# Attention scores from float32r halves in row-tiled pairs, with the numerators' causal mask moved to GpSimd

## The chip, the cores and the metric

One core of a Trainium2 chip runs the whole program. The metric is the device time of one execution in microseconds (us).

## The reference

Eight sequences of 1024 tokens with 256 channels pass through two attention blocks and a mixture of four experts. The first attention is unusual: numerator and denominator come from different scores, the numerator from rotated queries and keys and only up to the diagonal, the denominator from unrotated ones over all 1024 keys:

```
attn_num = exp(einsum('bhqd,bhkd->bhqk', q_rot, k_rot) / 4)
attn_den = sum(exp(einsum('bhqd,bhkd->bhqk', q, k) / 4), axis=-1, keepdims=True)
attn = where(causal == 0, 0, attn_num / attn_den)
y = attn @ v;   x = x + y @ w_out.T + b_out
```

The second attention is an ordinary causal softmax with 16 heads of 16 channels, whose keys and values come from a latent of 128 channels; its maxima are computed. Then each token is sent to the expert of its largest gate logit (hidden size 1024, relu).

## The kernel before

**Score operands.** A float32 head has 16 channels. So that scores from bfloat16 matmuls keep float32's accuracy, each query and key is split in three bfloat16 parts (`PARTS = 3`): VectorE's `split` items do cast, subtract, cast, subtract (L968 to L972). Six products of parts (`TERMS`) are stacked along the contraction: 6 x 16 = 96 rows a head (`STACK`). The parts go to DRAM (`head_parts`, L506) and come back stacked in `plain` (unrotated) and `turned` (rotated) for four heads at a time (`load_stack`, nine loads of 128 to 384 KB for both sides, L465). In the second attention three more rows carry the negated row maximum, also in three parts, against rows of ones.

**Work of a sequence.** 16 heads are four groups of four. A group has 12 steps (`STEPS`): four key blocks for queries 0 to 511, eight for 512 to 1023, and a step covers `w` = 128 to 512 queries of one block of 128 keys. Steps 0 to 3 and 8 to 11 are diagonal. An item `num` computes scores of a step in one or two PSUM slots (L726), adds -1e30 above the diagonal by a further matmul of an identity with a mask (L730), and ScalarE writes exp of it to `prob`, which has two buffers (L830). `pv` (L770) multiplies with the values, four heads in four column tiles of 32 of the array, in float32. `den` items of the first attention (L738) fill a slot with 1024 scores of one head and 128 queries; ScalarE takes exp and the sum (L837). `max` items of the second attention (L752, mask L755) fill a slot that VectorE reduces (L1068); `mx` transposes the maxima and `maxrow` brings them to `turned` by way of DRAM.

**Order.** One list of items is written out by hand (`attention`, `project_first`, `project_second`, `finish`), and each engine walks through it in that order. Three slots of two PSUM banks (`SLOTS = 3`) are given out round robin to all score, projection and transpose items; TensorE waits until a slot is drained. The `pv` of a step stands in the next step, behind its first `num`. One pass of the loop (7 passes) does the first attention of one sequence, with the second block's projections and the last sequence's finish beside it, and then the second attention with the next sequence's projections beside it. A start stage does one first attention and an end stage one second attention, then come the experts. GpSimd has two kinds of items here: `proj` (a multiply with the cosine table, L868) and `residual` (adds the bias to the reloaded x, L857, after a load by SyncE, L486).

Of the kernel before, what the change touches and what calls it, by code (L numbers as in the profile page):

```python
# [13 lines left out]
P = 128  # L14
D = 256
HEADS, HD = 16, 16
# [9 lines left out]
PARTS = 3  # L26

TERMS = [(0, 0), (1, 0), (2, 0), (0, 1), (1, 1), (0, 2)]
STACK = len(TERMS) * HD
# [9 lines left out]
F32 = mybir.dt.float32  # L39
I32 = mybir.dt.int32  # L40
# [91 lines left out]
def attention(a, q, beside):  # L132
# [12 lines left out]
    for s in range(NALL):  # L145
# [28 lines left out]
def maxima(g, q, at):  # L174

    blocks = ([(j, qb) for j in range(0, GROUP, 2) for qb in range(TT // 2)]
              + [(j, qb) for j in range(GROUP) for qb in range(TT // 2, TT)])
    return ([(at + n // 4, ("max", 1, g, j, qb, q)) for n, (j, qb) in enumerate(blocks)]
            + [(at + 5, ("mx", 1, g, q)), (at + 5, ("maxrow", g, q))])
# [49 lines left out]

class Plan:  # L230
# [4 lines left out]
    def __init__(self, items):  # L235
# [5 lines left out]
        self.slot = number(lambda x: x[0] in self.USE_SLOT)  # L241
# [18 lines left out]
        for x in items:  # L260
            if x[0] == "group":
                count[x[2] % 2] += 18 if x[1] == 0 else 9
                self.stacked[x[1:]] = count[x[2] % 2]
# [27 lines left out]
def build_sequences(nc, x, wqkv, wout, bout, norms, wq, wdkv, wuk, wuv, wo, lnp, gate, gate_b,  # L291
                    cos, sin, perm, ident_f, ident_b, mask_b, rows, chosen):

    scratch = nc.dram_tensor("head_parts", (6, HEADS, PARTS, HD, T), BF16, kind="Internal").ap()
    max_scratch = nc.dram_tensor("max_parts", (2, PARTS, GROUP, T), BF16, kind="Internal").ap()

    with ExitStack() as ctx:
# [3 lines left out]
        def sem(name):  # L301
# [22 lines left out]
        mask_sb = sb("mask_sb", [P, 2, P], BF16)  # L324
# [13 lines left out]
        rest = sb("rest", [P, T])  # L338
        parts = sb("parts", [P, 2, PARTS, T], BF16)
        vs = [sb(f"vs{a}", [P, TT, HEADS, HD + 1]) for a in range(2)]  # L340
        plain = sb("plain", [P, 2, 2, GROUP * T], BF16)
        turned = sb("turned", [P, 2, 2, GROUP * T], BF16)
        x_plain = plain[:, 0, 0, :].bitcast(F32).rearrange("p (t d) -> p t d", t=TT)
# [10 lines left out]
        mrow = sb("mrow", [GROUP * TT, 2, P])  # L354
        mpart = sb("mpart", [GROUP * TT, PARTS, P], BF16)
# [7 lines left out]
        ones_written = sem("ones_written")  # L363
        slot_filled = [sem(f"slot_filled{i}") for i in range(SLOTS)]
# [23 lines left out]
                    max_split, max_out, rows_out] + slot_filled + slot_drained + parts_out + stack_in + max_in)  # L388
# [6 lines left out]
        with nc.Block(no_gpsimd_drain=True) as block:  # L395
            @block.sync
            def _(sp):
                for dst, src in consts:
                    sp.dma_start(dst[:], src).then_inc(s_const, 16)
                sp.wait_ge(s_const, 16 * len(consts))  # L400

# [13 lines left out]
            def _(pool):  # L415

                for par in range(2):
                    nc.gpsimd.memset(turned[STACK:STACK + PARTS, par, 1, :], 1.0).then_inc(ones_written, 1)
                pool.wait_ge(ones_written, 2)

        def run(items, b, starts=False):
# [6 lines left out]
            xin = xs if starts else x_plain  # L428
# [25 lines left out]
            with nc.Block(no_gpsimd_drain=True) as block:  # L454

                @block.sync
                def _(sp):
                    def load_stack(dst, row, g, side, par):

                        h0 = GROUP * g  # L460
                        at = 0
                        for term in ([[0, 1, 2], [0, 1], [0]] if side == 0 else [[0], [0], [0], [1], [1], [2]]):
                            n = len(term) * HD
                            src = scratch[row, h0:h0 + GROUP, term[0]:term[-1] + 1].rearrange("h t d n -> (t d) h n")
                            sp.dma_start(dst[at:at + n, :].rearrange("p (h n) -> p h n", h=GROUP),  # L465
                                         src).then_inc(stack_in[par], 16)
# [1050 lines left out]
```

## Time and profile before

| what | value |
|---|---|
| median of three runs | 4740.36 us (4738.74 to 12269.93) |
| span of the profiled execution | 4740.0 us |
| start stage | up to about 345 us |
| seven passes of the loop | 345 to 3645 us |
| end stage | 3645 to 4015 us |
| experts | 4015 to 4740 us |
| TensorE busy | 3735.1 us (79%) |
| ScalarE busy | 2394.6 us (51%) |
| VectorE busy | 2234.8 us (47%) |
| GpSimd busy | 407.4 us (9%) |

PE is TensorE's matmuls, PEld its weight loads, DVE VectorE, ACT ScalarE, POOL GpSimd, SP SyncE; SPq are DMAs as they are issued. The end of a matmul is modelled: matmuls overlap in the rows, so the distance between two starts is what one costs. The times in brackets behind a row are idle time of the engine ahead of it and what ended it. The profiled execution's own time is its span.

### The profile page before, as it was taken

The page shows a single profiled execution, that of the slowest core. Times are in us where ns is not written, and L with a number is a line of the kernel's source. Part 1 is how long each engine was busy: PE and PEld are TensorE (multiplying, and loading weights), DVE is VectorE, ACT ScalarE, POOL GpSimd, SP SyncE. Part 2 cuts the span into 40 slices and gives each one's busy share as a digit, 9 for nine tenths or more (in the row PEclk, how much of TensorE's full clock was granted, in tenths as well). Part 3 has the DMA queues.
Part 4 walks back from the last instruction along what each step waited for, and adds up shares of the span by engine and source line. Part 5 has one row for each costly group of instructions (what it writes and reads, how often), then busy time and mean ns, then how long its engine had stood idle before and what let it go on. Part 6 is the DMA issues. An engine that isn't in the chain of part 4 may idle for free. (4 is left out here: it accounts for less than half of the span.)

```text
span 4740.0 us, 58354 instructions
## 1 busy us (share of the span) xinstructions
PE 3735.1 (79%) x21740; PEld 1782.1 (38%) x21741; DVE 2234.8 (47%) x3777; ACT 2394.6 (51%) x3653; POOL 407.4 (9%) x290
## 2 busy tenths in 40 slices
PE   4878887888788778877887788778877576198889
PEld 2223333433343333333333343334333333176556
DVE  4433565356535643564356435643565554022222
ACT  1868743874487448744874487448733032011111
POOL 1000000000000000000000000000000100522222
PEclk8989998999899989998999899989998788599999
DMA  5434224322532253224322531343133221211111
GB/s 126 94 81 84 60 53 107 79 59 54 116 76 52 63 113 70 52 59 110 75 54 63 109 79 46 68 108 81 47 70 78 55 42 50 85 44 46 39 42 39
DMA packets 195793, 335.04 MB, mean 71 GB/s; under 512 B 30926, under 2 KB 67919, under 8 KB 194272
## 3 DMA queue, kind: packets, MB, share of 16 engines
q1 hardware_dynamic: 184768, 305.12, 29.0%
q0 software_dynamic: 10752, 26.26, 1.8%
q8 instruction: 174, 2.85, 0.3%
q14 instruction: 99, 0.81, 0.1%
HBM read 221.27 MB, written 110.58 MB: 70 GB/s over the span
## 5 line engine op out<-in xcount | busy, mean ns | idle before, releaser
L830 ACT ACTIVATE prob<-slot 128x1024 f32<-128x1024 f32 (+2 forms) x1280 | 1183.5, 938 | 1376.6 <-PE slot L730 894.8
L837 ACT ACTIVATE slot<-slot 128x1024 f32<-128x1024 f32 x1024 | 1044.9, 1021 | 80.2 <-PE slot L738 80.2
L726 PE MATMUL slot<-turned 99*128 99x512 bf16 (+6 forms) x3072 | 803.5, 337 | 296.0 <-issue 89.3
L1068 DVE TENSOR_REDUCE maxes<-slot 128x1 f32<-128x768 f32 (+7 forms) x768 | 704.0, 954 | 316.9 <-PE slot L755 313.7
L738 PE MATMUL slot<-plain 96*128 96x512 bf16 x2048 | 626.6, 398 | 123.9 <-ACT slot L837 67.3
L770 PE MATMUL o_bank<-prob,vs 128*17 128x512 f32 (+3 forms) x6144 | 678.5, 516 | 19.0 <-ACT o_sb L848 8.7
L752 PE MATMUL slot<-turned 96*128 96x512 bf16 (+3 forms) x1536 | 425.7, 357 | 218.7 <-DMA turned<-head_parts 137.3
L726 PEld LDWEIGHTS slot<-turned 96*128 96x128 bf16 (+1 forms) x3072 | 280.8, 100 | 745.1 <-issue 262.9
L730 PE MATMUL slot<-mask_sb,idb 128*128 128x128 bf16 x2048 | 402.6, 225 | 0.0
L868 POOL TENSOR_TENSOR tmp<-tmp,table_sb 128x1024 f32<-128x1024 f32 x68 | 166.4, 2447 | 2647.3 <-ACT tmp L813 1638.3
L752 PEld LDWEIGHTS slot<-turned 96*128 96x128 bf16 x1536 | 133.0, 105 | 509.3 <-DVE maxes L1068 164.3
L738 PEld LDWEIGHTS slot<-plain 96*128 96x128 bf16 x2048 | 152.2, 100 | 448.2 <-ACT slot L837 182.4
L1404 ACT ACTIVATE hst<-ht_ps 128x1024 f32<-128x1024 f32 x68 | 69.6, 1024 | 443.2 <-PE ht_ps L1356 443.2
L1346 PE MATMUL h_ps<-w_sb,xgt 128*128 x544 | 253.4, 610 | 0.0
L1365 PE MATMUL y_ps<-w_sb,hst 128*128 x1088 | 246.2, 379 | 4.8 <-ACT hst L1404 4.8
L1417 DVE TENSOR_TENSOR hs<-h_ps,b_sb 128x1024 f32<-128x1024 f32 x68 | 83.3, 1224 | 344.9 <-PE h_ps L1346 344.9
L755 PE MATMUL slot<-mask_sb,idb 128*128 128x128 bf16 x1024 | 241.6, 244 | 0.0
L968 DVE CAST parts<-tmp 128x1024 bf16<-128x1024 f32 x104 | 105.2, 1011 | 275.8 <-ACT tmp L813 161.7
L1365 PEld LDWEIGHTS y_ps<-w_sb,hst 128*128 128x128 f32 x1088 | 206.4, 190 | 60.8 <-issue 36.2
L730 PEld LDWEIGHTS slot<-mask_sb,idb 128*128 128x128 bf16 x2048 | 206.5, 101 | 25.6 <-issue 17.5
L770 PEld LDWEIGHTS o_bank<-prob,vs 128*17 128x17 f32 x6144 | 104.4, 96 | 268.6 <-issue 220.4
L837 ACT ACTIVATION_READ_ACCUMULATOR slot<-slot 128x1 f32 x1024 | 198.1, 193 | 0.0
(143 smaller groups left out, 3575.0 us busy)
## 6 DMA issues: line engine op xcount, KB each, us to landing
head_parts<-parts SPq DMA_DIRECT2D x312, 256.0 KB
turned<-head_parts SPq DMA_DIRECT2D x455, 128.0 KB, 7.7
plain<-head_parts SPq DMA_DIRECT2D x231, 128.0 KB, 6.9
turned<-head_parts SPq DMA_DIRECT2D x65, 384.0 KB, 5.9
turned<-head_parts SPq DMA_DIRECT2D x65, 256.0 KB, 5.7
plain<-head_parts SPq DMA_DIRECT2D x33, 384.0 KB, 4.7
xs<-in_x SPq DMA_DIRECT2D x10, 1024.0 KB, 17.5
rows<-xn SPq DMA_DIRECT2D x9, 1024.0 KB, 4.3
```

Of the source, the lines that this page charges most:

```text
L726: last = nc.tensor.matmul(dst, head(turned, g % 2, 1, j, rows_)[:, kb * P:(kb + 1) * P], head(turned, g % 2, 0, j, rows_)[:, lo:lo + w], s ...
L730: last = nc.tensor.matmul(dst[:, 0:P], idb[:], mask_sb[:, 0, :], start=False, stop=True)
L738: last = nc.tensor.matmul(slot[:, cols], head(plain, g % 2, 0, j, STACK)[:, qb * P:(qb + 1) * P], head(plain, g % 2, 1, j, STACK)[:, cols] ...
L752: nc.tensor.matmul(slot[:, k * HALF + at:k * HALF + end], lhs, head(turned, g % 2, 1, j + k, STACK)[:, at:end], start=True, stop=end < w)
L755: last = nc.tensor.matmul(slot[:, k * HALF + w - P:k * HALF + w], idb[:], mask_sb[:, 1, :], start=False, stop=True)
L770: last = nc.tensor.matmul(o_bank[32 * j:32 * j + HD + 1, lo - half * HALF:HALF], vs[a][:, kb, GROUP * g + j, :], prob[:, plan.pv[item] % 2 ...
L830: nc.scalar.activation(dst.rearrange("p (h n) -> p h n", h=heads)[:, :, 0:w], slot[:].rearrange("p (h n) -> p h n", h=heads)[:, :, 0:w], A ...
L837: nc.scalar.activation(slot[:], slot[:], ACT.Exp, scale=SCALE, accum_out=sums[:, qb, h:h + 1]).then_inc(drained(item), 1)
L868: nc.gpsimd.tensor_tensor(cosq, qs[n % 2], table_sb[:, 0, :], ALU.mult).then_inc(cos_done, 1)
L1068: nc.vector.reduce_max(maxes[:].rearrange("p (j t) -> p j t", t=TT)[:, j:j + heads, qb], slot[:].rearrange("p (h n) -> p h n", h=heads)[:, ...
L1346: last = nc.tensor.matmul(h_ps[:, half * HALF:(half + 1) * HALF], xgt[:, k % 2, c * P:(c + 1) * P], w.rearrange("p e n -> p (e n)"), start ...
L1365: last = nc.tensor.matmul(y_ps[k % 2][:, 0:D], hst[:, k % 2, c, :], w.rearrange("p e n -> p (e n)"), start=c == 0, stop=c == HC - 1)
```

## The change

- Each query and key is split in two float32r parts (`PARTS = 2`): one copy and one subtraction on VectorE. Stacks have 4 x 16 = 64 rows in the first attention and 3 x 16 = 48, with 2 rows for the maximum, in the second. A head takes 64 array rows (`SIDE`), and heads 2r and 2r+1 stand beside each other in rows 0 to 63 and 64 to 127 of the same columns. Their matmuls carry the tile positions (0, 0) and (64, 0), follow each other and write to different PSUM banks.
- `den` items become pairs of heads that take two slots each, and so do `max` items of more than 512 keys; `max` items up to 512 keys stay in one slot. ScalarE and VectorE drain one slot after the other, as before.
- The numerators' mask matmuls are dropped. On each diagonal step GpSimd overwrites the upper triangle of the four heads' first 128 columns of `prob` with zeros, after both exponentials, and `pv` waits for it. The maxima keep their mask matmuls.
- Loads: ten for a stack pair of `plain` or `turned`, rows of 4 KB instead of 2 KB; the rows of ones come from DRAM. x is loaded to a part of `tmp` instead of `plain`.

```diff
-PARTS = 3
-TERMS = [(0, 0), (1, 0), (2, 0), (0, 1), (1, 1), (0, 2)]
-STACK = len(TERMS) * HD
+PARTS = 2
+STACKS = [[[(0, 2, 0), (0, 2, 32)], [(0, 2, 0), (1, 1, 32), (0, 1, 48)]],
+          [[(0, 2, 0), (0, 1, 32)], [(0, 1, 0), (0, 2, 16)]]]
+ROWS = [4 * HD, 3 * HD]
+SIDE = 64
+PAIRS = GROUP // 2
...
-            per = 16 // (4 * half + 4)
+            per = 8 // (4 * half + 4)
             at = per * (i - 4 * half)
-            dens = [("den", a, g, n % GROUP, 4 * half + n // GROUP, q) for n in range(at, at + per)]
-            early = per if i == NSTEP - 1 else per // 2
+            dens = [("den", a, g, n % PAIRS, 4 * half + n // PAIRS, q) for n in range(at, at + per)]
+            early = per if i == NSTEP - 1 else (per + 1) // 2
...
+    blocks = [(pr, qb) for pr in range(PAIRS) for qb in range(TT)]
+    return ([(at + n // 3, ("max", 1, g, pr, qb, q)) for n, (pr, qb) in enumerate(blocks)]
...
+def slot_keys(item):
+    if item[0] == "den" or (item[0] == "max" and item[4] >= TT // 2):
+        return [item[:-1] + (m, item[-1]) for m in range(2)]
+    return [item]
...
-                                last = nc.tensor.matmul(
-                                    dst, head(turned, g % 2, 1, j, rows_)[:, kb * P:(kb + 1) * P],
-                                    head(turned, g % 2, 0, j, rows_)[:, lo:lo + w], start=True, stop=not diagonal)
-                                if diagonal:
-                                    last = nc.tensor.matmul(dst[:, 0:P], idb[:], mask_sb[:, 0, :],
-                                                            start=False, stop=True)
+                                at = k % 2 * HALF + k // 2 * (HALF // 2)
+                                last = scores(slot[:, at:at + w], j,
+                                              head(turned, g % 2, 1, j, rows_)[:, kb * P:(kb + 1) * P],
+                                              head(turned, g % 2, 0, j, rows_)[:, lo:lo + w])
...
+                            if diagonal(s):
+                                pe.wait_ge(masked, plan.masked[("num", a, s, SCORE_SLOTS[i] - 1, q)] + 1)
...
+                        elif item in plan.masked:
+                            a, s = item[1:3]
+                            for k in range(SCORE_SLOTS[s % NSTEP]):
+                                wait_drained(pool, ("num", a, s, k, q))
+                            n = plan.pv[("pv", a, s, q)]
+                            block_ = prob[:, n % 2, :].rearrange("p (h n) -> p h n", h=GROUP)[:, :, 0:P]
+                            nc.gpsimd.affine_select(block_, block_, [[0, GROUP], [1, P]], ALU.is_ge, 0.0, base=0,
+                                                    channel_multiplier=-1).then_inc(masked, 1)
...
                             link(nc.vector.tensor_copy(parts[:, par, 0, :], src))
-                            link(nc.vector.tensor_tensor(rest[:], src, parts[:, par, 0, :], ALU.subtract))
                         else:
-                            link(nc.vector.tensor_copy(parts[:, par, 1, :], rest[:]))
-                            nc.vector.tensor_tensor(parts[:, par, 2, :], rest[:], parts[:, par, 1, :],
+                            nc.vector.tensor_tensor(parts[:, par, 1, :], src, parts[:, par, 0, :].bitcast(F32),
                                                     ALU.subtract).then_inc(split_done, 1)
```

## Rows read from the trace of the kernel before

**Rows 1.** Windows: us, then busy us of each engine, granted clock, DMA share, GB/s

```profile
90.00:344.00 254.00, 208.72 (x1112) 74.24 (x1112) 101.98 (x131) 200.51 (x336) 16.62 (x6) 0.94 0.46 96
820.00:1077.00 257.00, 227.51 (x1330) 97.86 (x1331) 117.36 (x241) 202.84 (x336) 13.91 (x5) 0.95 0.34 72
1077.00:1283.00 206.00, 159.77 (x1077) 70.79 (x1074) 131.92 (x182) 84.24 (x96) 9.93 (x4) 0.92 0.34 80
...
3800.00:4014.00 214.00, 152.63 (x1094) 71.92 (x1092) 104.00 (x173) 76.60 (x88) 0.00 (x0) 0.86 0.16 37
4015.00:4740.00 725.00, 558.90 (x2316) 385.92 (x2316) 143.85 (x239) 105.68 (x204) 197.72 (x208) 0.89 0.16 52
```

**Rows 2.** Waits of ScalarE from 820 to 1077: us, times, longest

```profile
ACT prob L830 <- PE slot L730: 36.2, 16, 17.6
ACT prob L830 <- PE slot L726: 23.4, 16, 3.6
ACT slot L837 <- PE slot L738: 8.9, 11, 1.7
```

**Rows 3.** Timeline of ScalarE, first attention: start us, us

```profile
2278.60 1.02 ACT L830 ACTIVATE prob<-slot 128x1024 f32<-128x1024 f32 x1
2279.50 1.03 ACT L837 ACTIVATE slot<-slot 128x1024 f32<-128x1024 f32 x1
...
2280.53 1.03 ACT L830 ACTIVATE prob<-slot 128x1024 f32<-128x1024 f32 x1
```

**Rows 4.** Timeline of TensorE: two steps, a mask, the gate

```profile
2218.70 0.23 PE L726 MATMUL slot<-turned 99*128 99x128 bf16 x1
2218.76 0.22 PE L730 MATMUL slot<-mask_sb,idb 128*128 128x128 bf16 x1
...
2276.33 1.05 PE L770 MATMUL o_bank<-prob,vs 128*17 128x512 f32 x8
2277.32 0.60 PE L726 MATMUL slot<-turned 96*128 96x512 bf16 x2
...
2279.68 0.60 PE L738 MATMUL slot<-plain 96*128 96x512 bf16 x2 [0.31 <-ACT prob L830]
2280.21 1.05 PE L770 MATMUL o_bank<-prob,vs 128*17 128x512 f32 x8
...
2294.28 3.63 PE L699 MATMUL slot<-gate_sb,xt 128*128 128x4 f32 x32
```

**Rows 5.** Timeline of VectorE, end stage: first reduction and transposed maxima of a group

```profile
3870.47 0.43 DVE L1068 TENSOR_REDUCE maxes<-slot 128x2 f32<-128x256 f32 x1 [5.29 <-PE slot L755]
...
3898.19 0.28 DVE L1077 TENSOR_SCALAR mrow<-t_bank 32x128 f32<-32x128 f32 x1 [0.38 <-PE t_bank L791]
```

**Rows 6.** Waits of TensorE in a second attention, 2493 to 2702

```profile
PE slot L752 <- DMA turned<-head_parts: 15.8, 3, 6.9
```

**Rows 7.** Timeline of TensorE, end of a second attention

```profile
2214.18 1.05 PE L770 MATMUL o_bank<-prob,vs 128*17 128x512 f32 x8
...
2220.08 0.41 PE L770 MATMUL o_bank<-prob,vs 128*17 128x128 f32 x8 [0.19 <-ACT prob L830]
```

**Rows 8.** Lines of GpSimd's multiply and the splits: duration ns min/median/max, first and last start

```profile
L868 POOL TENSOR_TENSOR tmp<-tmp,table_sb x68: 2337/2351/2867, 34.6 to 3784.4; 128x1024 f32<-128x1024 f32 x68
...
L968 DVE CAST parts<-tmp x104: 693/694/2896, 34.5 to 3793.6; 128x1024 bf16<-128x1024 f32 x104
L969 DVE TENSOR_TENSOR rest<-tmp,parts x104: 1224/1226/3269, 35.3 to 3794.3; 128x1024 f32<-128x1024 f32 x104
```

**Rows 9.** Timeline around the residual's load, steps 12 to 16

```profile
2301.37 5.11 SPq L465 DMA_DIRECT2D plain<-head_parts  x9
...
2310.91 0.41 SPq L486 DMA_DIRECT2D xs<-in_x  x1
...
2320.93 0.63 PE L770 MATMUL o_bank<-prob,vs 128*17 128x256 f32 x8
...
2329.31 4.52 POOL L857 TENSOR_TENSOR xs<-xs,bout_sb 128x2048 f32<-128x2048 f32 x1 [122.64 <-DMA xs<-in_x]
```

More of the change, by code:

```diff
@@ L39 @@
 F32 = mybir.dt.float32
+F32R = mybir.dt.float32r
 I32 = mybir.dt.int32
@@ L736, in _ @@
+                            keys = slot_keys(item)
+                            pair = [take(key) for key in keys]
                             for half in range(2):
                                 cols = slice(half * HALF, (half + 1) * HALF)
-                                last = nc.tensor.matmul(slot[:, cols], head(plain, g % 2, 0, j, STACK)[:, qb * P:(qb + 1) * P],
-                                                        head(plain, g % 2, 1, j, STACK)[:, cols], start=True, stop=True)
-                            give(item, last)
+                                for m in range(2):
+                                    last = scores(pair[m][:, cols], m,
+                                                  head(plain, g % 2, 0, 2 * pr + m, ROWS[0])[:, qb * P:(qb + 1) * P],
+                                                  head(plain, g % 2, 1, 2 * pr + m, ROWS[0])[:, cols])
+                                    if half == 1:
+                                        give(keys[m], last)
@@ L741, in _ @@
                         elif kind == "max":
-                            g, j, qb = item[2:5]
-                            if j == 0 and qb == 0:
+                            g, pr, qb = item[2:5]
+                            if pr == 0 and qb == 0:
                                 pe.wait_ge(stack_in[g % 2], 16 * plan.stacked[(1, g, q)])
-                            slot = take(item)
+                            keys = slot_keys(item)
+                            slots_ = [take(key) for key in keys]
@@ L757, in _ @@
-                            give(item, last)
+                            dst = [slots_[m] if len(keys) == 2 else slots_[0][:, m * HALF:(m + 1) * HALF] for m in range(2)]
+                            for at in range(0, w, HALF):
+                                end = min(at + HALF, w)
+                                for m in range(2):
+                                    nc.tensor.matmul(dst[m][:, at:end],
+                                                     head(turned, g % 2, 0, 2 * pr + m, ROWS[1])[:, qb * P:(qb + 1) * P],
+                                                     head(turned, g % 2, 1, 2 * pr + m, ROWS[1])[:, at:end],
+                                                     start=True, stop=end < w, tile_position=(SIDE * m, 0))
@@ L758, in _ @@
+                            for m in range(2):
+                                last = nc.tensor.matmul(dst[m][:, w - P:w], idb[:], mask_sb[:], start=False, stop=True)
+                                if m < len(keys) - 1:
+                                    give(keys[m], last)
+                            give(keys[-1], last)
                         elif kind == "pv":
```

170 lines of the change are left out of this document (87 added, 83 removed).

## The prediction

> **What bounds the kernel now.** I read the windows first [rows 1]. A pass of the loop has two halves: the first attention (257 us) and the second (206 us). The expert stage (725 us) shares no code with the change. In the first attention ScalarE is busy 202.84 of 257 us and TensorE 227.51, but a busy TensorE counts matmuls up to their modelled ends, and these overlap. So the second view is the waits of ScalarE there [rows 2]: 36.2 + 23.4 + 8.9 = 68.5 us, all for TensorE's scores; 17.6 us of it is the one wait at the loop's edge. About 51 us per pass is what a lighter TensorE could give back; the remaining 203 us are ScalarE's own. Third, the order of time: exponentials follow each other every 0.90 us (numerator) and 1.03 us (denominator, up to the next) [rows 3], so an undisturbed step of the second half with 512 queries lasts 2 x 0.90 + 2 x 1.03 = 3.87 us, and TensorE's prob-times-values matmuls come 3.88 us apart, at 2276.33 and 2280.21 [rows 4]. There ScalarE is the bound. It runs dry only where a projection, a gate or a transpose stands in TensorE's order: the gate's 32 matmuls take 3.63 us [rows 4].
>
> In the second attention nobody is full: TensorE 159.77, VectorE 131.92, ScalarE 84.24 of 206 us [rows 1]. The end stage runs the same attention without the next sequence's projections, and there the cycle can be seen bare. In three of its four groups 27.7 us, from the first maximum at 3870.5 to the maxima's transpose at 3898.2, are VectorE draining maxima [rows 5]. TensorE waits for the group's loads ahead of it, 15.8 us in three groups [rows 6]. The other steps last about as long as TensorE's own matmuls: at a group's end, from 2214.18 to 2220.49, the last four take 6.3 us [rows 7].
>
> **The change, part by part.**
>
> 1. *Scores in pairs.* Now a 512-column score matmul costs some 0.22 us (two take 0.60 with a tail of 0.16) and a mask matmul 0.06 [rows 4]. No row shows a float32r matmul or two row tiles. Bounds: the prob-times-values matmuls sit in four column tiles, in float32, eight instructions in 1.05 us [rows 4]; a 512-column pass at 2.4 GHz alone is 0.21, so 4 heads x 4 passes of it would be 3.4 us one after another, and tiles do run beside each other. Float32 is issued as two instructions of two passes each; float32r has one part on either side, so I take one pass, 0.21 us, for both heads together. The weights then are 4 bytes wide: the gate's matmuls, of 4 columns, are spaced by them, 3.63 / 32 = 0.11 us [rows 4]. A pair loads two, 0.22 us, so it costs 0.22 us however narrow. Ends: 0.22 us a pair; 0.43 if the tiles take turns; 0.86 with two passes as well. I take 0.22, nearest to the tiles' row.
>  In the first attention of one sequence: denominators 256 x 0.218 = 56 us become 128 x 0.22 = 28; numerators 192 matmuls with 73,728 columns, 31 us, become 96 pairs, 21; their 128 masks, 7.7 us, go. That is 45 us less. Against it, a switch between tilings: where the tiling changes, before and after prob-times-values, the next matmul starts when 0.07 us of the last are left (2277.32 against 2277.38, 2280.21 against 2280.28 [rows 4]), where others start at 0.16; so 0.1 us a switch. Some 60 new switches, 6 us; 39 remain.
>  The Trainium skill, "TensorEngine Tiling (Array Packing)", Key Properties, speaks against the change here: changing the tiling mode, not just the tile, drains the engine. The drain that the rows show is only this 0.1 us. If each new switch of both attentions also cost the 0.16 us tail once more, the sum would be some 15 us a pass worse; the row's 0.1 us stands in the sum.
>  What does it give? A step of 3.88 us now has some 0.9 us free on TensorE, afterwards 1.7. A long item gives ScalarE back the 0.8 us between; some 18 steps of the first attention hold one. **-14 us** a pass (0 to -25: the upper end is half of the 51 us). ScalarE's own time is unchanged. A pair takes two of the three slots, but while TensorE fills it (0.7 us with latency) ScalarE has a 0.90 us numerator in the third: nothing, where the pair costs 0.22; at 0.43 it no longer fits.
>
> 2. *Maxima in pairs.* 18,432 columns a group were 7.7 us of streaming plus masks; now 48 weight loads of 0.11 = 5.3 us, the same 32 masks and two switches for each of 16 items, 3.2 us: no gain. The paired items above 512 keys take two slots, and VectorE, which drained both, must wait for four matmuls and two masks, about 1 us, in five of eight. Before, it lost a part of that too: the stretch holds 24 such fills against 16 now [rows 5]. I make it 28.7 us: +1 us a group.
>
> 3. *The mask on GpSimd.* A new link between exponential and prob-times-values on 32 steps an attention: 4 x 128 elements. GpSimd's two-input multiply of 1024 takes 2.35 us [rows 8]. So 1.2 us for 512 at that rate, between 0.6 and 2.5; I take 1.25, 1.45 with two semaphores. TensorE is in order, so while it waits, the next scores wait behind it. Second attention, bare: from the end of exponential s, mask 1.45 + prob-times-values 0.95 + fill 0.5 = 2.9 us, against a numerator pair of 1.8 to 2.05 before it is needed; prob is double, so this costs 0.9 every second step. The four diagonal steps at a group's end go from 6.3 to 7.3 us, and closing adds 0.5. At a group's start the wait for loads [rows 6] covers it, then the maxima do; the fourth group has neither, +2. With +1 for the maxima in three groups: 4 x 1.5 + 2 + 3 = **+11 us** a pass. In the first attention a step has two or four denominators, 2.06 us or more, between: mask + values + one fill = 2.95 us fits in 3.1. Nothing.
>
> 4. *What the mask is queued behind.* GpSimd is in order too. At step 13 it waits for the residual: the load is issued at 2310.91 after 18 stack loads from 2301.37 on and the bias add starts at 2329.31 and ends at 2333.8 [rows 9]. The mask of step 14 comes behind it, and TensorE wants that product at 2320.93. Nobody waited then; now TensorE stands until about 2335, and ScalarE after it. 14 us by these rows, less 2 for a wait for the same add that is there already: 12. But the loads ahead become fewer and larger packets (4 KB), which may bring the residual 8 us earlier. 4 to 12, I take **+8 us** a pass. The eight cosine multiplies (2.35 us [rows 8]) wait for a projection's copy; a mask behind one comes up to 3 us late. Half are on non-diagonal steps or covered: **+4 us** in each attention.
>
> 5. *Splits.* Each of 12 loses a subtraction (1.226 us) and a cast (0.694) [rows 8]: 23 us of VectorE, two thirds in the second attention, where in two groups stores, splits and stack loads hold each other up. Two stores instead of three. **-8 us** there, -2 at the loop's edge. Extra masks will meet VectorE's two-input work: a cast of 0.694 us now lasts up to 2.896 [rows 8]; in the range only. TensorE's lighter numerators give **-5 us** where projections stand in the second attention. Loads of x into tmp, of the ones row and of maxima: one to three more issues each, beside other work, zero.
>
> **Sum.** First attention -14 + 8 + 4 = -2; second +11 - 5 - 8 + 4 = +2; edge -2: -2 us a pass, seven times -14. The start stage has the first attention without a residual: -14 + 4 + 2 for setup = -8. The end: four bare groups +11, less 4 for splits ahead: +7. Total -15 on the profiled 4740.0 us, which is the median of the runs (4740.36): **4725 us**. The clock: with TensorE lighter it is granted 0.86 in the end stage [rows 1], yet the bare steps there last as long as in the loop; nothing for it.
>
> **Rivals.**
> - *TensorE was the bound after all* (faster): the first attention gets back 25 us, the second 13 by relief and splits against a mask of 0.6 us costing 5, residual 4, multiplies 2 each: -25 + 4 + 2 - 13 + 5 + 2 - 2 = -27 a pass, -189; start -20: 4530. For it: the waits in rows 2 are all for TensorE. Against: 203 of 257 us are ScalarE's.
> - *The mask is slow* (slower): a select costing 2.5 us adds 1.25 to each link. Second attention: every second of 32 steps, 20 us, some hidden, +14; first: the 2.95 us become 4.2 against 3.1, on eight steps, +9; behind multiplies and residual +5. +28 a pass, 196, start 9, end 16: 4946. It decides from about 1.9 us an instruction. For: no select in the trace, and GpSimd's multiply takes 2.35 us where a two-input operation of VectorE on as many elements takes 1.226 [rows 8].
> - *The pairs take turns*: no relief beyond the masks' (9 of 14 and 5 of 5 us lost), the fill no longer hidden: +22 a pass, 154, +20 at the ends: about 4900. If float32r also needs two passes or more, denominators alone add 56 us of TensorE to each first attention: over 5400.
>  The Trainium skill, "GPSIMD Engine Reference", section 3.1, gives 512 elements in 0.77 us for a tight one-input loop, which speaks for the first rival; no run here shows it yet.
>
> **How the numbers follow.** Forecast 0.43; TensorE relief 0.22; slow mask 0.14; taking turns 0.12, more passes 0.05, rest 0.04. Range: from 4530 to 4930, the first rival up to the taking-turns case and most of the slow mask. Within 2% (4645 to 4835) is what a measurement of this kernel can hardly tell from no change; faster by more 0.25, same 0.43, slower 0.32.
>
> **What would show it.** Starts of denominator pairs 0.22 us apart with two starts nearly together, or 0.43; the duration of the select; ScalarE's waits in the first attention (51 to about 47, with one of some 8 us behind the bias add); the last four steps of a group, 6.3 to 7.3 us; the maxima's stretch, 28.7 us. Wrong if a select takes over 1.9 us, if tiling switches cost more than 0.1, or if ScalarE's waits shrink by over half.

## The result and the profile after

The changed kernel takes 5681.33 us (median of 4 runs, 5670.4 to 5685.9), the kernel before 4739.99 beside it: ratio 1.1998, 95% interval 1.1971 to 1.2025. One execution of the kernel before took 12269.93 us; the ratio goes by the others. Forecast were 4725 us and a range from 4530 to 4930. The change costs 941 us, and every stage that holds attention got longer: start up to 376 us (345 before), seven passes of 594 (471), end stage 425 (371). The experts, which share no code with the change, stayed at 722 (725).

The page of the kernel after; the third part is the granted clock of TensorE by slices, then groups of section 5 (busy us, mean ns | idle before, and what ended it):

```profile
span 5684.2 us, 55841 instructions
PE 3975.9 (70%) x19692; PEld 1918.6 (34%) x19693; DVE 2012.8 (35%) x3505; ACT 2420.5 (43%) x3653; POOL 766.0 (13%) x801
...
PEclk7777766776777676866786677767776775669999
...
L872 ACT ACTIVATE prob<-slot 128x1024 f32<-128x1024 f32 (+2 forms) x1280 | 1164.0, 936 | 1897.0 <-PE slot L693 1894.2
L806 PE MATMUL o_bank<-prob,vs 128*17 128x512 f32 (+3 forms) x6144 | 873.7, 651 | 193.5 <-POOL prob L917 181.6
L917 POOL TENSOR_SCALAR_AFFINE_SELECT prob<-prob 128x512 f32<-128x512 f32 x512 | 363.8, 712 | 3645.5 <-ACT prob L872 3559.2
```

No engine is full: TensorE went from 79% to 70% of the span, ScalarE from 51% to 43%. ScalarE's instructions last as long as before. What changed most visibly is TensorE's clock: 0.737 over the run, where the kernel before had 0.912. The first thing to read is therefore the windows, in the order of [rows 1] (us, busy us of PE, PEld, DVE, ACT and POOL, granted clock, DMA share, GB/s):

```profile
90.00:376.00 286.00, 201.43 (x984) 81.84 (x984) 71.11 (x107) 204.64 (x336) 40.94 (x38) 0.77 0.48 111
970.00:1296.00 326.00, 235.25 (x1204) 113.68 (x1205) 111.65 (x232) 206.22 (x336) 34.77 (x37) 0.75 0.32 69
1296.00:1557.00 261.00, 182.49 (x947) 73.60 (x943) 113.97 (x160) 84.03 (x96) 34.39 (x36) 0.68 0.31 75
4740.00:4960.00 220.00, 151.48 (x843) 67.45 (x835) 81.47 (x138) 66.72 (x77) 17.76 (x28) 0.67 0.12 26
4962.00:5684.00 722.00, 557.87 (x2316) 385.46 (x2316) 143.91 (x239) 105.56 (x204) 197.43 (x208) 0.89 0.16 53
```

The first attention went from 257 to 326 us, its clock from 0.95 to 0.75; the second from 206 to 261, from 0.92 to 0.68; the experts kept 0.89. The clock has two levels, 2.4 and 1.2 GHz, and a granted 0.75 says that about half of the stretch ran at 1.2.

ScalarE's waits in the first attention, as [rows 2] (us, times, longest):

```profile
ACT prob L872 <- PE slot L693: 92.8, 31, 23.9
ACT slot L878 <- PE slot L693: 49.6, 47, 13.6
```

142.4 us against 68.5, so 74 us more in a stage that is 69 us longer. The prediction's 47 leaves out the one wait at the loop's edge, 17.6 us before and 23.9 now; without it 118.5 us stand against 47. A stretch of TensorE's timeline at either clock shows why (as [rows 4]; from 2219 to 2221 the clock is at its upper level, from 2239 to 2249 at 1.2 GHz):

```profile
2220.67 0.73 PE L693 MATMUL slot<-plain 64*128 64x512 f32 x4 [1.53 <-ACT prob L872]
2221.33 1.55 PE L806 MATMUL o_bank<-prob,vs 128*17 128x512 f32 x8
...
2241.65 1.22 PE L693 MATMUL slot<-plain 64*128 64x512 f32 x4 [0.59 <-ACT slot L878]
2242.80 0.63 PE L806 MATMUL o_bank<-prob,vs 128*17 128x128 f32 x8
```

A denominator item (two heads, four matmuls of 512 columns) costs 0.66 us at the upper level and 1.15 at the lower. Before, the same work was four matmuls of 0.22 us, 0.88 in all [rows 4]: at the upper level the pairs are quicker, at the lower they are slower. Last the maxima of the end stage, where [rows 5] had 27.7 us from the first reduction to the transposed maxima (timeline of VectorE, with two items of TensorE's):

```profile
4781.62 0.43 DVE L1119 TENSOR_REDUCE maxes<-slot 128x2 f32<-128x256 f32 x1 [6.69 <-PE slot L788]
...
4792.48 1.12 PE L783 MATMUL slot<-turned 48*128 48x512 f32 x4 [1.18 <-DVE maxes L1119]
4793.86 2.09 DVE L1119 TENSOR_REDUCE maxes<-slot 128x1 f32<-128x896 f32 x2 [1.52 <-PE slot L788]
...
4796.09 1.22 PE L783 MATMUL slot<-turned 48*128 48x512 f32 x4 [1.44 <-DVE maxes L1119]
...
4821.35 0.28 DVE L1128 TENSOR_SCALAR mrow<-t_bank 32x128 f32<-32x128 f32 x1 [0.51 <-PE t_bank L828]
```

39.7 us, all of it at 1.2 GHz. With two of three slots in one item the engines take turns: TensorE waits 1.18 us until VectorE has drained, then VectorE 1.52 until TensorE has filled. The reductions themselves last as before.

### The profile page after: what moved, and what is told of

It reads as the page before. It is cut to its first block and busy times, and to the rows that moved or that the text cites. A ratio compares the mean times of both kernels' runs of the same rounds, so it can differ in the third digit from the quotient of the medians.

```text
span 5684.2 us, 55841 instructions
## 1 busy us (share of the span) xinstructions
PE 3975.9 (70%) x19692; PEld 1918.6 (34%) x19693; DVE 2012.8 (35%) x3505; ACT 2420.5 (43%) x3653; POOL 766.0 (13%) x801
## 5 line engine op out<-in xcount | busy, mean ns | idle before, releaser
L806 PE MATMUL o_bank<-prob,vs 128*17 128x512 f32 (+3 forms) x6144 | 873.7, 651 | 193.5 <-POOL prob L917 181.6
L1119 DVE TENSOR_REDUCE maxes<-slot 128x1 f32<-128x640 f32 (+7 forms) x768 | 706.8, 954 | 774.6 <-PE slot L788 773.4
L693 PE MATMUL slot<-turned 50*128 50x512 f32 (+6 forms) x3072 | 677.4, 494 | 261.0 <-issue 129.6
L917 POOL TENSOR_SCALAR_AFFINE_SELECT prob<-prob 128x512 f32<-128x512 f32 x512 | 363.8, 712 | 3645.5 <-ACT prob L872 3559.2
L693 PE MATMUL slot<-plain 64*128 64x512 f32 x2048 | 478.0, 547 | 479.3 <-ACT slot L878 195.3
L783 PE MATMUL slot<-turned 48*128 48x512 f32 (+3 forms) x1536 | 410.4, 593 | 401.3 <-DVE maxes L1119 192.8
L693 PEld LDWEIGHTS slot<-turned 64*128 64x128 f32 (+1 forms) x3072 | 313.8, 225 | 759.0 <-issue 516.9
L693 PEld LDWEIGHTS slot<-plain 64*128 64x128 f32 x2048 | 213.6, 239 | 667.2 <-issue 587.9
L783 PEld LDWEIGHTS slot<-turned 48*128 48x128 f32 x1536 | 201.8, 291 | 692.9 <-issue 364.7
L788 PE MATMUL slot<-mask_sb,idb 128*128 128x128 bf16 x1024 | 197.3, 294 | 0.0
```

The lines of the kernel that those rows point to most:

```text
L693: return nc.tensor.matmul(dst, lhs, rhs, start=True, stop=True, tile_position=(SIDE * (j % 2), 0))
L783: nc.tensor.matmul(dst[m][:, at:end], head(turned, g % 2, 0, 2 * pr + m, ROWS[1])[:, qb * P:(qb + 1) * P], head(turned, g % 2, 1, 2 * pr + ...
L788: last = nc.tensor.matmul(dst[m][:, w - P:w], idb[:], mask_sb[:], start=False, stop=True)
L806: last = nc.tensor.matmul(o_bank[32 * j:32 * j + HD + 1, lo - half * HALF:HALF], vs[a][:, kb, GROUP * g + j, :], prob[:, plan.pv[item] % 2 ...
L917: nc.gpsimd.affine_select(block_, block_, [[0, GROUP], [1, P]], ALU.is_ge, 0.0, base=0, channel_multiplier=-1).then_inc(masked, 1)
L1119: nc.vector.reduce_max(maxes[:].rearrange("p (j t) -> p j t", t=TT)[:, j:j + heads, qb], slot[:].rearrange("p (h n) -> p h n", h=heads)[:, ...
```

## The experiments

Each ratio is to the kernel before, timed on the same chip; the interval is of 95%.

**1. The mask back on TensorE.** The changed kernel with its numerators' mask matmuls and without GpSimd's select.

```diff
+                                if diagonal(s) and k % 2:
+                                    for at in (k // 2 * (HALF // 2), HALF + k // 2 * (HALF // 2)):
+                                        last = nc.tensor.matmul(slot[:, at:at + P], idb[:], mask_sb[:, 0, :],
+                                                                start=False, stop=True)
...
-                            if diagonal(s):
-                                pe.wait_ge(masked, plan.masked[("num", a, s, SCORE_SLOTS[i] - 1, q)] + 1)
```

> The changed kernel with the numerators' mask back as matmuls on TensorE (bfloat16 identity times mask, after each pair), and no GpSimd mask. Theory A, the clock: TensorE's lighter and more broken work let the granted clock fall to half (0.74 on the mean, 0.91 before), and each score, product and projection then costs double; the masks give it a little more work and take the waits away: clock 0.78 to 0.82, about 5350 us. Theory B, the links: the waits behind GpSimd (13.9 us at the residual, 9.7 us in the second attention, a pass) are what costs by themselves: 24 us a pass, about 5500 us at an unchanged clock of 0.74.

5682.94 us, ratio 1.203 (1.1975 to 1.2086), clock 0.747. Over the run the select costs nothing that can be measured, but that is the sum of two stages that moved apart. The windows of its second pass:

```profile
963.00:1274.00 311.00, 248.25 (x1333) 117.18 (x1333) 109.43 (x233) 206.58 (x336) 13.95 (x5) 0.78 0.34 73
1274.00:1550.00 276.00, 211.07 (x1073) 84.88 (x1073) 111.47 (x159) 85.10 (x96) 9.94 (x4) 0.66 0.30 71
```

In this pass the first attention is shorter without the select (311 us at a clock of 0.78, against 326 at 0.75), and a wait of some 14 us behind the residual is gone; the second attention is longer with the mask matmuls (276 us against 261, at 0.66 and 0.68). The slow-mask rival is out.

**2. Only the mask, on the kernel before.**

```diff
-                                if diagonal:
-                                    last = nc.tensor.matmul(dst[:, 0:P], idb[:], mask_sb[:, 0, :],
-                                                            start=False, stop=True)
...
+                            nc.gpsimd.affine_select(block_, block_, [[0, GROUP], [1, P]], ALU.is_ge, 0.0, base=0,
+                                                    channel_multiplier=-1).then_inc(masked, 1)
```

> The kernel before with one part of the change alone: the numerators' mask by GpSimd on the exponentials, scores from bfloat16 as before. Theory A: 15 us a pass by the waits and something for a lower clock (0.85): about 4900 us. Theory B: the waits alone, 24 us a pass less the 7.7 us of mask matmuls, clock unchanged near 0.9: about 4850 us. If the mask's link is the main cause of the slowdown, over 5200 us.

4845.53 us, ratio 1.0258 (1.0209 to 1.0306), clock 0.893: +117 us, some 14 a pass. Windows of two of its passes, first and second attention in turn:

```profile
834.00:1102.00 268.00, 217.47 (x1205) 89.02 (x1206) 120.62 (x243) 202.96 (x337) 36.24 (x37) 0.94 0.34 69
1102.00:1310.00 208.00, 158.32 (x945) 64.78 (x942) 134.81 (x181) 83.84 (x96) 36.85 (x36) 0.89 0.33 78
2286.00:2555.00 269.00, 220.67 (x1197) 89.09 (x1196) 120.00 (x241) 202.43 (x336) 36.28 (x37) 0.93 0.30 66
2555.00:2764.00 209.00, 158.17 (x949) 64.89 (x947) 135.29 (x182) 83.94 (x96) 36.85 (x36) 0.89 0.34 78
```

The cost stands in the first attention, 257 and 255 us before, where TensorE waits 14.8 and 13.3 us once for a mask behind the residual's bias add. The second attention, 206 and 209 us before, hardly moved: TensorE waits there for masks too, 13.7 us in one of them, and what the missing mask matmuls give back seems to cover it. The mask doesn't explain 941.

**3. More matmuls in the changed kernel.** One dummy matmul of 128 x 512, bfloat16, ahead of each score item, two ahead of each product; the results go nowhere.

```diff
+                        if kind in ("pv", "num", "den", "max"):
+                            warm(item, 2 if kind == "pv" else 1)
```

> The changed kernel with more work on TensorE and nothing else: two bfloat16 matmuls of 128 x 512 into the transposes' bank ahead of each prob-times-values item and one ahead of each score item, their results unused. At full clock they are 0.22 us each, over 90 us a pass. Theory A: the granted clock comes back to 0.88 or more and the kernel gets faster although it does more, under 5250 us. Theory B: the chains get longer by each of them: 5700 to 6200 us.

5925.11 us, ratio 1.2543 (1.2445 to 1.2641), clock 0.859. The clock rises, so it answers to what the array does; the added work, some 480 matmuls a pass or over 100 us at 0.22 each, makes a pass only some 30 us longer, so most of it came back with the clock or filled waits. In the first attention the clock is back at 0.93, and the stage still lasts 323 us against 326 without the dummies and 257 in the kernel before. It is no gain.

**4. Denominators and wide maxima in one slot each,** one head after the other, as before the change; float32r and 64 rows stay.

```diff
-            dens = [("den", a, g, n % PAIRS, 4 * half + n // PAIRS, q) for n in range(at, at + per)]
+            dens = [("den", a, g, n % GROUP, 4 * half + n // GROUP, q) for n in range(at, at + per)]
```

> The changed kernel with denominators, and maxima over 512 keys, of one head and one slot as before the change (float32r, 64 rows a head, numerators in pairs). Theory A: TensorE has the same matmuls one after another, so it is busier and the clock is higher (0.80), 5300 us. Theory B: a pair that takes two of three slots is what makes VectorE and ScalarE wait, 30 us or more a pass: 5400 us at a clock that hardly moves. If pairs are harmless and only save time: 5800 us.

5506.82 us, ratio 1.1657 (1.1556 to 1.1759), clock 0.744. Two slots of three for one item cost some 160 to 175 us (by the ratios or by the times), but the clock is where it was. Heads beside each other save TensorE time, 0.33 us for two against 0.33 for one, and this kernel is still faster without it.

**5. The kernel before with 64 array rows.** The same instructions, bfloat16, but each score matmul uses only the first 64 rows of its stack; it leaves out the products of parts in rows 64 and up and the subtraction of the maximum.

```diff
-                                    dst, head(turned, g % 2, 1, j, rows_)[:, kb * P:(kb + 1) * P],
-                                    head(turned, g % 2, 0, j, rows_)[:, lo:lo + w], start=True, stop=not diagonal)
+                                    dst, head(turned, g % 2, 1, j, 64)[:, kb * P:(kb + 1) * P],
+                                    head(turned, g % 2, 0, j, 64)[:, lo:lo + w], start=True, stop=not diagonal)
```

> The kernel before with only the first 64 of the 96 or 99 stacked rows in all score matmuls; it leaves out the products of parts (0,1) and (0,2) partly and the row maximum. Same instructions, same durations, fewer array rows. Theory A1 (the clock falls because the scores use fewer rows of the array): clock 0.80 or lower, over 5000 us. Theory A2 (the clock falls because of float32r or of its gaps): clock 0.91, 4730 us.

5718.74 us, ratio 1.2099 (1.2027 to 1.2172). Nothing of the change is in this kernel but the number of rows, and it is as slow. (Its scores differ too, as products are left out; experiments 11 and 12 hold the data alike.) Its page, and the windows of one pass:

```profile
PE 5154.5 (90%) x21740; PEld 2015.4 (35%) x21741; DVE 2252.8 (39%) x3777; ACT 2433.7 (43%) x3653; POOL 408.1 (7%) x290
...
PEclk7778657775777677856785688667777765669999
```

```profile
972.00:1297.00 325.00, 308.57 (x1325) 115.17 (x1325) 117.99 (x241) 205.34 (x335) 13.90 (x5) 0.75 0.26 58
1297.00:1566.00 269.00, 256.80 (x1079) 82.86 (x1079) 133.46 (x183) 86.56 (x98) 10.09 (x4) 0.68 0.27 62
```

Clocks of 0.75 and 0.68 and lengths of 325 and 269 us: nearly the changed kernel's. And TensorE is busy for 90% of the span: in this kernel it is not idleness of the matmul queue that the clock followed. At the upper level a matmul of 512 columns starts 0.22 us after the last with 64 rows as with 96; at the lower, 0.40 to 0.43. The Trainium skill, "TensorE: Matmul & The Clock Gate", section "Why this matters for your kernels", says that a matmul over 32 rows takes the same time as one over 128; by the spacing at one level the trace agrees, by the run the kernel with fewer rows is a fifth slower.

**6. Denominators over all 128 rows,** on top of 4: one matmul over both heads' rows where one over a head's 64 stood (leaves out the separation of the two heads' denominators).

```diff
-                                last = scores(slot[:, cols], j, head(plain, g % 2, 0, j, ROWS[0])[:, qb * P:(qb + 1) * P],
-                                              head(plain, g % 2, 1, j, ROWS[0])[:, cols])
+                                both = lambda side: plain[:, g % 2, side, j // 2 * T:(j // 2 + 1) * T]
+                                last = nc.tensor.matmul(slot[:, cols], both(0)[:, qb * P:(qb + 1) * P],
+                                                        both(1)[:, cols], start=True, stop=True)
```

> The one-slot variant of the changed kernel (5507 us, clock 0.744) with the denominators' float32r matmuls over all 128 rows, both heads of a pair at once; it leaves out the separation of the two heads in the denominators. Theory A1: the clock in the first attention comes back to 0.85 or more, 5200 us. Theory A2: no change, 5450 to 5550 us and 0.74.

5339.81 us, ratio 1.1297 (1.1227 to 1.1368), clock 0.793.

**7. First-attention numerators over 128 rows too,** on top of 6 (leaves out the separation of the two heads there as well); the edit is the same one on `turned`.

> The kernel after with one-slot items and denominators over 128 rows (5340 us, clock 0.793), and now first-attention numerators also over all 128 rows, one matmul where a head of a pair stood (leaves out the separation of the two heads there). If rows set the clock: clock 0.81 or more and 5150 to 5280 us. If it was the denominators' shape alone: 5340 within 1%.

5248.94 us, ratio 1.1082 (1.1026 to 1.1139), clock 0.814. Each of the two steps widens matmuls without adding a column, the clock goes up and the time goes down, some 167 and 91 us. The windows of one pass, first and second attention, of 4 and then of 7:

```profile
944.00:1251.00 307.00, 266.47 (x1207) 132.13 (x1207) 112.80 (x233) 204.68 (x337) 34.78 (x37) 0.76 0.35 74
1251.00:1506.00 255.00, 204.20 (x941) 87.42 (x941) 112.54 (x158) 83.74 (x96) 35.23 (x36) 0.67 0.32 76
...
885.00:1160.00 275.00, 237.73 (x1203) 131.01 (x1205) 112.31 (x232) 203.86 (x336) 35.29 (x37) 0.94 0.37 82
1160.00:1414.00 254.00, 204.75 (x947) 89.17 (x945) 113.23 (x160) 83.94 (x96) 35.22 (x36) 0.68 0.31 77
```

Only the stage whose matmuls were widened moves: the first attention goes from clock 0.76 and 307 us to 0.94 and 275 (6 alone: 0.91 and 280), the second stays at 0.67 or 0.68 and some 255. So in the changed kernel too the rows of a matmul move the clock of their stage. With the clock back at 0.94, against 0.95 in the kernel before, 18 us remain over its 257. Both steps also take away tiling switches, and the second runs one after the other what was a pair, so the times are not the rows' alone.

**8. bfloat16 in place of float32r** in the changed kernel, pairs and slots as they are (leaves out accuracy of the scores; transfers have half the bytes).

```diff
-        parts = sb("parts", [P, 2, PARTS, T], F32R)
+        parts = sb("parts", [P, 2, PARTS, T], BF16)
...
-        plain = sb("plain", [P, 2, 2, PAIRS * T], F32R)
+        plain = sb("plain", [P, 2, 2, PAIRS * T], BF16)
```

> The changed kernel with bfloat16 for float32r in parts, stacks and maxima; pairs of heads in row tiles, paired slots and the GpSimd mask stay. It leaves out the third bfloat16 part, so scores carry about 16 bits. If float32r's weight loads and gaps are the cause (a matmul of 512 columns takes 0.33 us where bfloat16 takes 0.22): pairs 0.22 us apart, about 4900 us. If row tiles and the lower clock are the cause whatever the type: 5400 us or more, clock 0.75.

5033.4 us, ratio 1.0649 (1.0589 to 1.071), clock 0.79. A denominator item of this kernel and one of the changed kernel at the upper level (TensorE's timeline, then weight loads by line):

```profile
302.45 0.61 PE L693 MATMUL slot<-plain 64*128 64x512 bf16 x4 [1.64 <-ACT prob L872]
302.99 1.76 PE L806 MATMUL o_bank<-prob,vs 128*17 128x512 f32 x8
...
L693 PEld LDWEIGHTS slot<-plain 64*128 64x128 bf16 x2048 | 78.4, 99 | 726.6 <-issue 642.8 <-ACT slot L878 38.4 <-DVE maxes L1119 12.8
```

```profile
L693 PEld LDWEIGHTS slot<-plain 64*128 64x128 f32 x2048 | 213.6, 239 | 667.2 <-issue 587.9 <-ACT slot L878 30.1 <-ACT prob L872 14.0
```

In bfloat16 pairs follow each other after a median of 0.22 us, in float32r after 0.30 to 0.34 (denominators at the upper level). The forecast's 0.22 is the bfloat16 price. A weight load lasts 99 ns on average in one and 239 in the other; at the upper level alone the medians are 93 and 186. The Trainium skill, "TensorE: Matmul & The Clock Gate", section "Weight-path perf modes", has the fast weight load only for inputs that are not FP32; the trace agrees, with these two rows, if float32r counts as FP32 there: the experts' float32 weights take 190 ns in the changed kernel's profile. The halved transfers are in the 5033 too: TensorE's wait for the second attention's stack loads goes from 171.4 to 14.1 us over the run, so the gain is not the matmuls' alone.

**9. bfloat16, one slot each, mask on TensorE** together (leaves out accuracy as 8).

> bfloat16 halves in 64 rows a head as in the run with bfloat16 halves, numerators in pairs, but denominators and maxima over 512 keys in one slot and the numerators' mask on TensorE. It leaves out the third part. Float32r as the cause: about 4650 us, two splits fewer, smaller loads. Row use as the cause of the clock: 5300 us, clock 0.76.

4789.37 us, ratio 1.0133 (1.0077 to 1.0189), clock 0.821. With float32r, the paired slots and the GpSimd mask gone, the narrow tiles are left, and the kernel is level with the one before within 2%. That was nearer to what had been expected of float32r as the cause (4650) than of the rows (5300). But two parts instead of three bring a gain of their own, which stands in it: the fair neighbour is experiment 11, at 4478 us and 0.947, with two bfloat16 parts and no narrow tile.

**10. Rows of zeros in the kernel before.** Denominators and the second attention's numerators run over 128 rows, of which 96 or 99 hold data; x is loaded to `tmp`, as in the change.

```diff
-            rows_ = STACK + PARTS * a
+            rows_ = 96 + 32 * a
...
+                nc.gpsimd.memset(plain[96:P], 0.0).then_inc(ones_written, 1)
+                nc.gpsimd.memset(turned[96:P], 0.0).then_inc(ones_written, 1)
```

> The kernel before with its score stacks padded by rows of zeros: denominators and the second attention's numerators run over all 128 array rows instead of 96 or 99; first-attention numerators and maxima keep 96 (maxima 98). Same instructions and same result. If rows in use alone move the granted clock (the theory after the 64-row run): the clock goes above 0.92 and the time falls, 4620 to 4710 us. If the 64-row run was slow for another reason than the rows, or if the clock is already as high as it goes: 4730 to 4750, clock 0.91.

4741.56 us, ratio 1.0013 (0.9996 to 1.003), clock 0.919. A miss: from 96 rows up there is little left to win. The passes do get shorter, some 471 to 468 us (first attention 254, clock 0.97), but the start stage, which now writes the zeros, is some 22 us longer.

**11. Two bfloat16 parts, one head after the other, padded.** The kernel before with `PARTS = 2` (leaves out each third part, so accuracy): 64 rows of data, zeros up to 96 for first-attention numerators and for maxima, up to 128 for denominators and second-attention numerators. Splits lose a cast and a subtraction, a stack pair has six loads instead of nine.

```diff
-PARTS = 3
-TERMS = [(0, 0), (1, 0), (2, 0), (0, 1), (1, 1), (0, 2)]
+PARTS = 2
+TERMS = [(0, 0), (1, 0), (0, 1), (1, 1)]
...
+                nc.gpsimd.memset(plain[64:P], 0.0).then_inc(ones_written, 1)
+                nc.gpsimd.memset(turned[64:P], 0.0).then_inc(ones_written, 1)
```

> Two bfloat16 parts instead of three (leaves out each third part, so scores have less accuracy), 64 rows of data padded by zeros to 96 or 128 array rows, one head at a time as before; 12 splits shorter by a cast and a subtraction, six stack loads instead of nine. If rows set the clock: 4500 to 4620 us, clock above 0.92, and the splits and loads are worth about 20 us a pass. If only the data's density matters (zeros count as idle rows): clock near 0.74 and over 5500. If splits and loads were hidden: as the padded kernel before.

4478.36 us, ratio 0.9455 (0.942 to 0.9489), clock 0.947: faster than both kernels, the price being the accuracy of two bfloat16 parts.

**12. The same without the padding in the first attention.** Same instructions, same data, same result as 11; denominators and first-attention numerators over the 64 rows of data.

```diff
-                            rows_ = 96 + 32 * a
+                            rows_ = 64 + 64 * a
...
-                                last = nc.tensor.matmul(slot[:, cols], head(plain, g % 2, 0, j, P)[:, qb * P:(qb + 1) * P],
-                                                        head(plain, g % 2, 1, j, P)[:, cols], start=True, stop=True)
+                                last = nc.tensor.matmul(slot[:, cols], head(plain, g % 2, 0, j, 64)[:, qb * P:(qb + 1) * P],
+                                                        head(plain, g % 2, 1, j, 64)[:, cols], start=True, stop=True)
```

> The kernel of the padded two-part run (4478 us, clock 0.947), the same instructions, but denominators and first-attention numerators over the 64 rows of data instead of 128 or 96; the second attention keeps its padding. Same result. If the rows that an instruction uses set the clock, zeros or not: the first attention's granted clock falls below 0.8 and each gets 40 to 70 us longer, eight of them: 4800 to 5040 us. If only the data does: 4478 within 1%.

4897.23 us, ratio 1.034 (1.0306 to 1.0373), clock 0.853. The windows of one pass, first and second attention, of 11:

```profile
774.00:1026.00 252.00, 222.01 (x1326) 95.14 (x1327) 109.23 (x231) 202.88 (x336) 13.90 (x5) 0.98 0.26 53
1026.00:1208.00 182.00, 154.85 (x1079) 69.26 (x1079) 112.59 (x160) 84.19 (x96) 9.92 (x4) 0.97 0.28 65
```

and of 12:

```profile
867.00:1163.00 296.00, 286.08 (x1326) 109.68 (x1326) 109.63 (x231) 204.96 (x336) 13.90 (x5) 0.82 0.22 45
1163.00:1344.00 181.00, 155.06 (x1079) 69.58 (x1079) 112.49 (x160) 84.41 (x98) 9.91 (x4) 0.97 0.27 65
```

This is the cleanest pair of the study. The first attention, where the rows differ, goes from clock 0.98 and 252 us to 0.82 and 296 (in two later passes of 12, 0.75 and 316); the second, where they don't, stays at 0.97 and 182 or 181. The instruction counts are equal. Over the run some 419 us hang on rows of zeros: in these two runs the clock follows the rows that an instruction uses, whether or not they hold anything.

## Why the prediction was wrong, step by step

**The step that failed** is the last sentence of the sum: "The clock: with TensorE lighter it is granted 0.86 in the end stage [rows 1], yet the bare steps there last as long as in the loop; nothing for it." Lighter was thought of as fewer matmuls. What the change also does is make each matmul narrower in the array, 64 or 50 rows instead of 96 or 99, and for that no row of before gave a price: all its score matmuls have 96 rows or more. The pairs' price, which no row showed either, was bounded from both sides; the clock was not. [Rows 1] had granted clocks from 0.95 down to 0.86 in stages of the same kernel, which at least said that the clock was not a given. Experiments 5 and 12 show it on kernels without pairs: rows taken away, +997 us in all matmuls of scores (5718.74 against 4721.58 on the same chip), +419 in those of the first attention. Experiments 6 and 7 show it in the changed kernel's own first attention, 32 us a pass.

That 5 and the changed kernel end at the same clock, 0.736 and 0.737, is in part luck. In the changed kernel two narrow score matmuls run side by side, where 5 runs them one at a time; and its TensorE does less, while added matmuls raised its clock to 0.859 (experiment 3). How much of its fall is narrow matmuls and how much less work was not separated. Nor is the clock all of the 941 us. In ratios to the kernel before, the runs line up as 0.9455 (11: two bfloat16 parts, padded), 1.0133 (9: narrow tiles, numerators in pairs), 1.0649 (8: paired slots and the select) and 1.1998 (the change: float32r). In this order the steps are worth some -260, +320, +245 and +640 us, and the last, float32r with its doubled transfers, is the largest. The granted clock falls at every one of the last three, 0.947, 0.821, 0.79, 0.737, so each holds a part of the clock's price.

**Term 1, pairs: -14 us a pass.** The mechanism was right in part: two heads do run side by side (starts 3 to 33 ns apart), and neither of the taking-turns rivals came true. The size was off: 0.30 to 0.34 us a pair, not 0.22, at the upper level, and 0.56 to 0.59 at the lower. The sentence "while TensorE fills it (0.7 us with latency) ScalarE has a 0.90 us numerator in the third: nothing" was to hold short of 0.43 a pair; at the lower level it didn't, and experiment 4 prices paired slots, maxima included, at some 160 to 175 us. So this term, forecast as a gain, was mis-sized twice: in the price of a float32r pair and in the slots.

**Term 2, maxima: +1 us a group.** 39.7 us instead of 28.7 in the end stage, all at the lower clock.

**Term 3, the mask: +11 us in the second attention.** A select takes 0.71 us, not 1.25, near the low end of 0.6 to 2.5. In experiment 2 the second attention, where the term had its 11 us, went from 206 to 208 us and from 209 to 209; the 14 us a pass stand in the first, and are term 4's. In the changed kernel TensorE waits 9.8 us for masks in a second attention, and taking the select away made that stage longer (experiment 1). The Trainium skill's time for a tight loop, 0.77 us for 512 elements ("GPSIMD Engine Reference", section 3.1), came close.

**Term 4, the queue behind the residual: 4 to 12, taken 8.** This mechanism was right. The wait stands in the trace of the pass from 2162 to 2487, with the size of the rows' own sum of 14, not of the 8 (TensorE's wait, us, times, longest; then GpSimd's bias add, for which it waits):

```profile
PE o_bank L806 <- POOL prob L917: 13.9, 1, 13.9
...
2272.06 4.49 POOL L898 TENSOR_TENSOR xs<-xs,bout_sb 128x2048 f32<-128x2048 f32 x1 [17.39 <-DMA xs<-in_x]
```

That fewer and larger packets would bring the residual 8 us earlier is not borne out: from the load's issue to the bias add it is 20.2 us (2251.84 to 2272.06), where it was 18.4 [rows 9]. Experiment 2 has the same wait, 13.3 to 14.8 us, and there it is what the mask costs.

**Term 5, splits: -10 us a pass.** In the changed kernel it can't be seen apart; TensorE's wait for the stack loads in a second attention did not get shorter, 20.1 us where it was 16.4. In experiments 10 and 11, padded alike, third parts and three of nine loads less are worth some 29 us a pass, 27 of them in the second attention (209 against 182, and its clock goes from 0.92 to 0.97 with it). Splits and loads were not tried apart.

**Rivals.** TensorE's relief, 4530, did not come, and the slow mask was not slow. The slower side had been given to mechanisms of waits and prices; none was the clock. Three things that the runs showed make the loss: the clock, where narrow rows alone cost as much on the kernel before; slots in pairs, 160 to 175 us; and float32r, whose exchange for bfloat16 gives some 640 (half the bytes and quicker weight loads, with the clock up from 0.737 to 0.79). They overlap and aren't to be added. What stays open is how much each would cost at the clock of before, as no run holds float32r pairs there; experiment 3 comes nearest, at 0.859 over the run and 0.93 in the first attention, with its own added work.

## What to carry to other kernels

When a change makes matmuls use fewer rows of the array, ask what happens to TensorE's granted clock before counting a gain, even where the columns and instructions stay the same; zeros in the unused rows kept it here (experiment 11), at the price of some 22 us of setup (experiment 10), but a head padded like that leaves no rows for a second one beside it. Read the clock by stage in the windows of the kernel before, and give a cost that no row bounds a range on both sides. Where an item takes two of three slots, reckon its fill at the lower clock too. And read an experiment by stages: twice here, in 1 and 2, the sum over the run hid where the cost was.

## What the runs showed of the hardware

- Score matmuls of 64 rows instead of 96 or 99, bfloat16, same instructions: granted clock 0.736 against 0.912, time 1.21 times, with TensorE busy 90% of the span.
- Rows of zeros count like data: 64 rows of data padded to 96 or 128 ran the first attention at 0.98, unpadded at 0.75 to 0.82.
- Widening the changed kernel's first-attention matmuls from 64 to 128 rows (one-slot items, float32r) raised the clock of that stage from 0.76 to 0.94; the second attention, unchanged, stayed at 0.67 to 0.68.
- Two row tiles of 64 rows run side by side, starts 3 to 33 ns apart; a pair of 512 columns costs 0.22 us in bfloat16, 0.30 to 0.34 in float32r, a single one in float32r 0.33.
- Weight loads of 64 x 128 at the upper clock: 93 ns in bfloat16, 186 in float32r.
- GpSimd's select over 128 x 512 float32 takes 0.71 us.
